# Scale and shift of the second layer norm: from VectorE to GpSimd in the second feed-forward stage

**Profile.** The page is one execution under the profiler, slowest core; times in us unless marked ns, Lnnn a source line. Parts: engine busy times, 40 slices in busy tenths (PEclk is TensorE's granted clock), DMA queues, the critical chain, the costliest instruction groups (busy, mean ns, idle before and its releaser), DMA issues.

```text
span 4521.3 us, 25891 instructions; the slowest of 8 cores (4479.7 to 4521.3 us)
## 1 busy us (share of the span) xinstructions
PE 1579.8 (35%) x5840; PEld 605.2 (13%) x5958; DVE 3265.3 (72%) x3272; ACT 1702.2 (38%) x1059; POOL 144.3 (3%) x224
## 2 busy tenths in 40 slices
PE   0478781005666666640002212212122122221222
PEld 0123330001222222210000101101011010010111
DVE  2577763537777777756278888888888888888886
ACT  0111110003333333320045655565555555655554
POOL 0000001210000000001000000000000000000000
PEclk9977775557888888765556656656566565665666
DMA  7233424571222212246501211211112112112121
GB/s 197 45 93 85 103 66 130 167 179 37 65 65 65 60 55 65 66 146 235 126 19 23 47 28 42 47 28 42 38 32 47 28 42 47 28 42 41 30 46 33
DMA packets 372405, 314.27 MB, mean 70 GB/s; under 512 B 331238, under 2 KB 331287, under 8 KB 360986
## 3 DMA queue, kind: packets, MB, share of 16 engines
q1 hardware_dynamic: 343066, 178.34, 16.3%
q0 software_dynamic: 29184, 134.26, 10.2%
HBM read 146.90 MB, written 83.89 MB: 51 GB/s over the span
## 4 chain that ended last, share of the span: by engine, by line
DVE 36%; ACT 5%; DMA 3%; issue 3%; SPq 2%; DVEq 1%; PE 1%; ACTq 0%; POOL 0%; POOLq 0%
DVE rl L1113 20%; DVE qx L1127 3%; DVE u L1080 3%; DVE u L1086 3%; DVE tcol L1093 3%; DMA h1b<-h_scr 3%; ACT u L1214 3%; SPq L994 2%; ACT sgn L1173 2%; DVE outf L1138 1%; DVE wpk L62 1%; DVE wpy L65 0%; DVE wpk L63 0%; DVEq L52 0%; DVEq L43 0%
## 5 line engine op out<-in xcount | busy, mean ns | idle before, releaser
L1113 DVE SCALAR_TENSOR_TENSOR rl<-sgn,rl 128x2048 f32<-128x2048 bf16 x512 | 1173.6, 2292 | 276.7 <-ACTq L1178 192.4
L1173 ACT ACTIVATE sgn<-rl,ladb 128x2048 bf16<-128x2048 f32 x512 | 1025.0, 2002 | 749.7 <-DVEq L1118 713.9
L1260 PE MATMUL pp<-w2t,qx2f 128*128 128x512 bf16 x2007 | 508.5, 417 | 1745.8 <-DMA qx2f<-qx 1742.7
L840 PE MATMUL pp<-w1t,xf 128*128 128x512 bf16 x2001 | 541.6, 417 | 12.7 <-issue 5.3
L524 PE MATMUL pq<-xrf,wqt 128*128 128x512 bf16 x1506 | 425.0, 452 | 250.8 <-DMA xrf<-xr 160.0
L1260 PEld LDWEIGHTS pp<-w2t,qx2f 128*128 128x128 bf16 x2048 | 213.0, 105 | 2041.4 <-issue 1844.6
L726 DVE TENSOR_TENSOR r<-r,b1l 128x1024 f32<-128x1024 f32 x256 | 313.6, 1225 | 21.8 <-issue 3.4
L724 DVE TENSOR_SCALAR b1l<-r 128x1024 f32<-128x1024 f32 x256 | 177.7, 694 | 166.2 <-ACTq L776 149.1
L786 ACT ACTIVATE h1t<-pp,st_d 128x1024 bf16<-128x1024 f32 x128 | 142.5, 1113 | 353.5 <-PE pp L844 353.5
L524 PEld LDWEIGHTS pq<-xrf,wqt 128*128 128x128 bf16 x1536 | 168.4, 111 | 508.4 <-issue 505.7
L840 PEld LDWEIGHTS pp<-w1t,xf 128*128 128x128 bf16 x2048 | 192.0, 104 | 287.9 <-issue 135.6
(11 more groups left out here) (136 smaller groups left out, 1452.2 us busy)
## 6 DMA issues: line engine op xcount, KB each, us to landing
w1c<-w POOLq DMA_DIRECT2D x64, 512.0 KB, 4.2
h_scr<-h1t SPq DMA_DIRECT2D x32, 1024.0 KB, 5.1
w2c<-w POOLq DMA_DIRECT2D x16, 2048.0 KB, 11.1
h1b<-h_scr SPq DMA_DIRECT2D x32, 1024.0 KB, 5.2
xt<-x POOLq DMA_DIRECT2D x32, 512.0 KB, 5.6
out<-xt POOLq DMA_DIRECT2D x32, 512.0 KB, 4.3
xbt<-x SPq DMA_DIRECT2D x32, 512.0 KB, 5.8
out<-outf POOLq DMA_DIRECT2D x32, 512.0 KB, 5.3
```

What stands on the lines that cost most here:

```text
L840: t.matmul(pp[:, 512 * half:512 * (half + 1)], XF1[:, dc, (m % 2) * 128:(m % 2 + 1) * 128], W1T[:, dc, hi:hi + 512], start=(dc == 0), stop ...
L1113: v.op(lambda m=m, u=u, cb=cb: nc.vector.scalar_tensor_tensor(RL[:, m % 2, 2048 * u:2048 * (u + 1)], SGN[:, m % 2, u, :], -cb, RL[:, m % 2 ...
L1173: s_.op(lambda m=m, b=b, u=u: nc.scalar.activation(SGN[:, m % 2, u, :], RL[:, m % 2, 2048 * u:2048 * (u + 1)], ACT.Sign, bias=LADB[:, b:b ...
L1260: ins = t.matmul(pp[:, 512 * half:512 * (half + 1)], QX2F[:, hc, :], W2T[:, hc, 512 * half:512 * (half + 1)], start=(hc == 0), stop=(hc == ...
```

**Starting point.**

- Time, median of 3 runs: 4502.49 us (4501.61 to 4513.96)
- The profiled execution's own time: 4523.02 us
- Its span (slowest core): 4521.3 us
- Spans of the 8 cores: 4479.7 to 4521.3 us
- Busy over the whole span: VectorE, ScalarE, TensorE, GpSimd: 72%, 38%, 35%, 3%
- Stretch 2270 to 4520 us (2250 us, the last stage): VectorE busy: 1870.03 us
- The same stretch: ScalarE, TensorE, GpSimd busy: 1269.55, 508.51, 27.32 us

**Reference program.**

```
xn  = layernorm(x)
out = x + attn(xn) + ffn(xn)

ffn(xn):                              # D = 1024, H = 4096
  h = layernorm(xn) * ln1_g + ln1_b
  h = bitlinear(h, w1, b1)            # -> H
  h = gelu(h)
  h = layernorm(h) * ln2_g + ln2_b    # over H
  h = bitlinear(h, w2, b2)            # -> D

bitlinear(x, w, b):
  x: per token, scale = 127 / max|x|, rounded to integers, divided by scale
  w: rounded to -1, 0, 1 times its mean absolute value
  return x @ w.T + b
```

**Modification.** The multiplication of U2 by G2REP and the addition of BL2REP leave VectorE's program and are issued by GpSimd, in place, for all 32 sub-tiles. GpSimd waits for ScalarE's U2 (`s_su2`), and a new semaphore `s_pgb` tells VectorE that the addition is done; VectorE waits for it before the maximum, which stays after step 4 of the ladder. The DMA of sub-tile n-2's output is issued by GpSimd behind the two operations of sub-tile n. Nothing else changes.

```diff
@@ -203,7 +203,7 @@
...
+        s_pgb = SEM("s_pgb")
...
@@ -1015,12 +1015,25 @@
                     g.dma_start(G2REP[0:1, :], g2_h[0:1, :]).then_inc(s_gr, 16)
                     g.dma_start(BL2REP[0:1, :], bl2_h[0:1, :]).then_inc(s_gr, 16)
                     g.dma_start(B2REP[0:1, :], b2_h[0:1, :]).then_inc(s_gr, 16)
-                    for m in range(NT * NS - 2):
-                        g.wait_ge(s_ve2, m + 1)
-                        g.dma_start(
-                            out_h[(m // 4) * TT + (m % 4) * 128:(m // 4) * TT + (m % 4 + 1) * 128, :],
-                            OUTF[:, m % 2, :], accum_op=A.add,
-                        ).then_inc(ga_sem(m), 16)
+                    for n in range(NT * NS):
+                        if n == 0:
+                            g.wait_ge(s_vbc, 24)
+                        g.wait_ge(s_su2, n + 1)
+                        gw.op(lambda n=n: nc.gpsimd.tensor_tensor(
+                            U2[:, n % 2, :], U2[:, n % 2, :], G2REP[:, :], A.mult),
+                            ins=[U2, G2REP], outs=[U2])
+                        gw.flush()
+                        gw.op(lambda n=n: nc.gpsimd.tensor_tensor(
+                            U2[:, n % 2, :], U2[:, n % 2, :], BL2REP[:, :], A.add),
+                            ins=[U2, BL2REP], outs=[U2]).then_inc(s_pgb, 1)
+                        gw.flush()
+                        if n >= 2:
+                            m = n - 2
+                            g.wait_ge(s_ve2, m + 1)
+                            g.dma_start(
+                                out_h[(m // 4) * TT + (m % 4) * 128:(m // 4) * TT + (m % 4 + 1) * 128, :],
+                                OUTF[:, m % 2, :], accum_op=A.add,
+                            ).then_inc(ga_sem(m), 16)
                     for m in (NT * NS - 2, NT * NS - 1):
                         g.wait_ge(s_ve2, m + 1)
                         g.dma_start(
@@ -1075,21 +1088,9 @@
                         v.flush()
                         vec.engine_nop().then_inc(s_vst2, 1)
 
-                    def gam_sub(n):
-                        vec.wait_ge(s_su2, n + 1)
-                        v.op(lambda n=n: nc.vector.tensor_tensor(
-                            U2[:, n % 2, :], U2[:, n % 2, :], G2REP[:, :], A.mult),
-                            ins=[U2, G2REP], outs=[U2])
-                        v.flush()
-
-                    def bet_sub(n):
-                        v.op(lambda n=n: nc.vector.tensor_tensor(
-                            U2[:, n % 2, :], U2[:, n % 2, :], BL2REP[:, :], A.add),
-                            ins=[U2, BL2REP], outs=[U2])
-                        v.flush()
-
                     def scales_sub(n):
                         sl = n % 4
+                        vec.wait_ge(s_pgb, n + 1)
                         v.op(lambda sl=sl, n=n: nc.vector.reduce_max(
                             TCOL[:, sl:sl + 1], U2[:, n % 2, :], axis=AX, apply_absolute_value=True),
                             ins=[U2], outs=[TCOL])
@@ -1147,14 +1148,9 @@
                             stats_tile((n + 2) // 4)
                         if n == 0:
                             stats_tile(0)
-                            vec.wait_ge(s_vbc, 24)
-                            gam_sub(0)
-                            bet_sub(0)
                             scales_sub(0)
                         else:
-                            inj = {2: (lambda n=n: gam_sub(n)),
-                                   3: (lambda n=n: bet_sub(n)),
-                                   4: (lambda n=n: scales_sub(n))}
+                            inj = {4: (lambda n=n: scales_sub(n))}
                             if n >= 2:
                                 inj[5] = (lambda n=n: outf_sub(n - 2))
                             peel_sub(n - 1, inj)
```

More of the change, by code:

```diff
@@ L205, in build_program @@
         s_ls = SEM("s_ls"); s_lv = SEM("s_lv")
-        s_pg = SEM("s_pg"); s_vsc = SEM("s_vsc"); s_sr = SEM("s_sr"); s_bh2 = SEM("s_bh2"); s_ga2 = SEM("s_ga2"); s_tq1b = SEM("s_tq1b"); s_bxl2 = SEM("s_bxl2"); s_sh1b = SEM("s_sh1b"); s_so2 = SEM("s_so2"); s_so3 = SEM("s_so3"); s_so4 = SEM("s_so4"); s_dx2 = SEM("s_dx2"); s_dx3 = SEM("s_dx3")
+        s_pg = SEM("s_pg"); s_vsc = SEM("s_vsc"); s_sr = SEM("s_sr"); s_bh2 = SEM("s_bh2"); s_ga2 = SEM("s_ga2"); s_tq1b = SEM("s_tq1b"); s_bxl2 = SEM("s_bxl2"); s_sh1b = SEM("s_sh1b"); s_so2 = SEM("s_so2"); s_so3 = SEM("s_so3"); s_so4 = SEM("s_so4"); s_dx2 = SEM("s_dx2"); s_dx3 = SEM("s_dx3"); s_pgb = SEM("s_pgb")
         s_vs = SEM("s_vs");  s_vw = SEM("s_vw");  s_ve = SEM("s_ve");  s_va = SEM("s_va")
```

**Outcome.** The edit cost 3.0% of the run time.

The changed kernel takes 4641.11 us (median of 9 runs), the kernel before 4505.9 us beside it (median of 10): a ratio of 1.0301, 95% interval 1.0282 to 1.0321, or 135 us more. The whole of it lies in the last stage: from the start of ScalarE's first U2 to that of its last, each of the eight cores takes 129 to 135 us longer (core 7: 2250.0 us, 2118.7 before). The granted TensorE clock is no part of it: over that stretch it was 0.60 on the slowest core, 0.61 before. The two profiled executions differ by only 109 us (4630.2 and 4521.3 us on their slowest cores), because core 6 of the kernel before began its last stage 30 us later, with a granted clock of 0.72 up to there against 0.75.

What follows compares the result with a forecast made beforehand. VectorE was taken to bound the last stage; exclusion costs a net 6.2 us a sub-tile, 190 us in 31, plus some 9 us for the first: 4502 + 199 = 4701 us. Predicted 4700 us, range 4290 to 4770, chance of slower 0.63.

Steps and rivals of the forecast that it cites:

- What the change saves: VectorE, last stage: two operations of 4.43 us leave the chain, with gaps 9.15 us in each of 31 sub-tiles, 284 us.
- Exclusion: Ladder steps beside GpSimd's operations, both reading two SBUF tensors: VectorE stands 15.3 us against 9.15 saved, 190 us in 31 sub-tiles.
- the idle time before its first ladder operation: VectorE idles 2.4 us before 3421.60 anyway, taken off GpSimd's 17.7 us to give a standstill of 15.3 us.
- GpSimd's speed: The two moved operations on GpSimd: assumed at half of VectorE's speed, 17.7 us together.
- The first sub-tile: Start of the last stage: nothing hides GpSimd's two operations there, some 9 us more.
- The other side: Rival: engines don't exclude each other, about 8 us a sub-tile saved, less 9: near 4265 us; chance of faster 0.32.
- its 17.0 us: GpSimd's free time from U2 ready, 3419.23 us, to the maximum due at 3436.24 us; overrun by about 1 us.
- The other way: Rival: exclusion holds but GpSimd is nearly as fast as VectorE, so the time hardly changes; chance of the same 0.05.

**Why the prediction was right.**

**The cause.** The change makes the kernel 135 us slower because VectorE's ladder operations, which take two inputs from SBUF, stand still while GpSimd's multiplication and addition run, which take two as well. In each sub-tile the two ladder operations (steps of the rounding, 128x2048 each) that meet them last 7.95 and 9.76 us instead of 2.29 us: 13.1 us lost, where the moved operations had cost VectorE 9.15 us. That is 4.0 us more, 123 us in 31 sub-tiles; with nearly 8 us for the first, 131 us of the measured 135. The cores' own times agree: in the last stage each of them takes 129 to 135 us longer.

It was shown from both sides. With the ladder's first operand of the three steps concerned read from PSUM (f32 zeros in place of bf16 signs, so that their subtraction is left out, in this run and in the one it is compared with), the same change takes the kernel from 4498.48 to 4232.24 us, and both engines run side by side at their own speed (2.29 us; 7.98 and 7.97 us). With the engines kept apart by a wait, the time rises by only some 29 us over the changed kernel (ratio 1.0365 against 1.0301), 1.0 us a sub-tile in the trace: their overlap had been worth almost nothing. With the multiplication alone moved, one ladder operation a sub-tile was held, for 7.96 us, and the kernel took 4543.31 us, 0.9% more than the kernel before.

**What the change saves.** The prediction took 9.15 us in each of 31 sub-tiles, 284 us, off VectorE's path. That held nearly: the groups that left had 283.2 us in all, and where nothing held VectorE, 266 us were gained net of a first sub-tile longer by 7.7 us. By the traces of that pair the saving is 8.9 us a sub-tile, 0.2 us less than the 9.15 that the prediction took with its gaps.

**Exclusion.** It assumed that the engines exclude each other where both read two tensors from SBUF, and that VectorE then stands still for GpSimd's time less the idle time before its first ladder operation. That is what happened: the held operations end 2.15 us after GpSimd's, so nearly all of their 2.29 us is done afterwards. When it was assumed, no row showed it. The Trainium skill (SBUF — State Buffer, Who interferes with whom) states that a VectorE instruction with two SBUF inputs contends with a GpSimd instruction that reads SBUF, because its second input comes through a shared read interface. By its Summary: rules for kernel authors, on the same page, the second of the two to issue blocks fully until the first is done. The traces agree: beside GpSimd's multiplication a ladder operation took 2.29 us with one SBUF input and 7.95 us with two.

**The size.** 4700 us was forecast, 199 us more; 135 us was measured. The mis-sized term is GpSimd's speed. It was assumed at half of VectorE's, 8.85 us an operation; it is 7.95 us, 1.8 times VectorE's 4.43 us. The two together take 15.9 us instead of 17.7, which by itself makes 1.8 us a sub-tile, 56 us in 31, out of the 64 us of the miss. The rest is small. The standstill is 13.1 us where 15.9 - 2.4 = 13.5 us would follow from that speed, since 0.14 us of each held operation is done while GpSimd works, and GpSimd's second operation begins before VectorE's second does; the saving that is 0.2 us short works the other way. The first sub-tile, put at 9 us, made ScalarE's next step wait 22.10 us instead of 14.36, 7.7 us more. The GPSIMD Engine Reference of the Trainium skill (Performance versus the Vector engine) has 1.96 for that ratio, at 2048 elements a partition; at 4096 elements, with the second input in bf16, these traces have 1.8, and the measurement decides.

**The other side.** The strongest way to a faster kernel was that the engines don't exclude each other, near 4265 us, with GpSimd overrunning its 17.0 us by 1 us. With the hold removed the kernel took 4232.24 us: the counter-case was close in size, and its condition was not met in the changed kernel. GpSimd didn't overrun either: its two operations and the gap took 16.2 us, and the maximum started 0.8 us after they ended. The other way, that the time hardly changes because GpSimd is nearly as fast as VectorE, fell with the 7.95 us against 4.43.

What stays open: which property of the two instructions is needed. On VectorE's side the place and the type of the first input changed together, from bf16 in SBUF to f32 in PSUM. On GpSimd's side, that its reading of SBUF does it, and not its writing, is what the Trainium skill says (SBUF — State Buffer, Who interferes with whom); no run here had a GpSimd instruction that only writes.

**What to carry to other kernels.**

Before moving elementwise work from VectorE to GpSimd, look at what VectorE will be running at the same moment: if that has two inputs in SBUF and GpSimd's work reads SBUF too, as here, count GpSimd's whole duration as VectorE's standstill, less only the time in which VectorE idles anyway, and compare it with what is saved. Here that is 13.1 us against 9.15. With neighbours that take one of their inputs from PSUM, the same move took 6% off the time (4498.48 to 4232.24 us).

In a profile the hold shows as busy time: a group of equal instructions whose mean rises although nobody changed it. Ask for single instructions and compare the end of the long one with the end of the other engine's.

**What the runs showed of the hardware.**

- The hold is exact enough to calculate with: a ladder operation of 2.29 us that meets a GpSimd operation ends 2.14 to 2.16 us after it, in all 62 cases in the trace of the changed kernel and in all 31 of the one with a single operation moved.
- It goes both ways and in turn: after its multiplication GpSimd doesn't keep VectorE out for its next operation, but waits for VectorE's held one; its addition is recorded at 9.71 us and takes 7.92 us where VectorE stands aside.
- Neither place nor type of the first input changes the speed of a scalar_tensor_tensor of 128x2048 with nothing beside it on GpSimd: 2292 ns with f32 from PSUM, 2293 ns with bf16 from SBUF. It does change what happens beside GpSimd: with the first kind 2.29 us, with the second 7.95 us and more.
